# Attention and expert layer on 8 cores: context chunks shared by both DMA queues, fewer matmuls on ones, first-quarter additions together

## The diff under test

Five things change:

- The key weights, the context chunks and x are spread over both hardware queues (SyncE's and ScalarE's). Each context chunk goes in two column halves, one on each queue. ScalarE issues the last three of its loads after it has split chunk 0.
- The matmuls on ones go from 27 to 16.
- VectorE makes all four second-half additions of the first quarter before the third query's correction. The temperature operations move to the end of the attention.
- In the front, ScalarE and VectorE take the turned x before the second key tile, and ScalarE takes the second part of the value weights before the last two key tiles. The two shared PSUM banks change roles between queries and values.
- The high and low split of the seventh key tile moves from unit 14 to unit 15.

```diff
-WARM_HALF = 3
-WARM_LOW = (3, 2, 0)
-WARM_NEXT = (4, 3, 0)
+WARM_HALF = 1
+WARM_LOW = 3
...
-HIGH_KEY_UNITS = {14: 6, 17: 7}
+HIGH_KEY_UNITS = {15: 6, 17: 7}
...
-        query_bank = [out_ps, side_ps, side_ps, side_ps]
-        value_bank = [out_ps, out_ps, side_ps, out_ps, side_ps, out_ps]
+        query_bank = [side_ps, out_ps, out_ps, out_ps]
+        value_bank = [side_ps, side_ps, out_ps, side_ps, out_ps, side_ps]
...
+        def load_wk(eng, k):
+            eng.dma_start(w_raw[KEY][:, k, 0:KC], w_in_t[k * P:(k + 1) * P, E:E + KC]).then_inc(wk_loaded[k], 16)
+
+        def load_ctx(eng, k, f):
+            part = slice(SO[f], SO[f] + SH[f])
+            eng.dma_start(ctx_raw[:, k, part], ctx_t[k * P:(k + 1) * P, part]).then_inc(ctx_loaded[k + (k > 0 or f)], 16)
+
+        def load_x(eng, c):
+            eng.dma_start(x_in[:, c, :], x[c * TW:(c + 1) * TW, :]).then_inc(x_loaded, 16)
...
         def _(eng):                                        # SyncE
             eng.dma_start(mask_u8[:, :], mask.partition_broadcast(1)).then_inc(mask_loaded, 16)
-            for k in range(KT):
-                if k == 2:
-                    eng.dma_start(x_in[:, :, :], x.rearrange("(c t) e -> t c e", c=TC)).then_inc(x_loaded, 16)
-                eng.dma_start(w_raw[KEY][:, k, 0:KC], w_in_t[k * P:(k + 1) * P, E:E + KC]).then_inc(wk_loaded[k], 16)
-            eng.dma_start(ctx_raw[:, KT - 1, SH[0]:S], ctx_t[(KT - 1) * P:KT * P, SH[0]:S]).then_inc(ctx_loaded[KT], 16)
+            load_wk(eng, 0)
+            load_ctx(eng, 0, 1)
+            load_ctx(eng, 1, 1)
+            load_x(eng, 0)
+            load_wk(eng, 2)
+            load_ctx(eng, 2, 1)
+            load_ctx(eng, 3, 1)
             eng.dma_start(w_raw[QUERY][:, :, 0:2 * P], w_in_t[:, 0:2 * P].rearrange("(k p) e -> p k e", p=P))\
...
-            for f in range(2):                             # ScalarE
-                part = slice(SO[f], SO[f] + SH[f])
-                eng.dma_start(ctx_raw[:, 0, part], ctx_t[0:P, part]).then_inc(ctx_loaded[f], 16)
-            for k in range(1, KT - 1):
-                eng.dma_start(ctx_raw[:, k, :], ctx_t[k * P:(k + 1) * P, :]).then_inc(ctx_loaded[k + 1], 16)
-            eng.dma_start(ctx_raw[:, KT - 1, 0:SH[0]], ctx_t[(KT - 1) * P:KT * P, 0:SH[0]]).then_inc(ctx_loaded[KT], 16)
+            load_ctx(eng, 0, 0)
+            load_wk(eng, 1)
+            load_ctx(eng, 1, 0)
+            load_ctx(eng, 2, 0)
             for k in range(KT):
...
+                if k == 0:
+                    load_x(eng, 1)
+                    load_wk(eng, 3)
+                    load_ctx(eng, 3, 0)
...
             high_key(0)
-            high_key(1)
             for c in range(TC):
                 high_x(c)
+            high_key(1)
             high_wv(0)
-            for j in range(2, K_TILES):
+            for j in range(2, 4):
                 high_key(j)
             high_wv(1)
+            for j in range(4, K_TILES):
+                high_key(j)
...
-            for j in range(2):                             # VectorE
-                low_key(j)
+            low_key(0)
             for c in range(TC):
                 low_x(c)
-            for j in range(2, K_TILES):
+            for j in range(1, K_TILES):
                 low_key(j)
...
-            for h in range(HG - 1):
+            for h in range(HG):
                 add(h, 1)
             low_query(2)
-            eng.wait_ge(temp_loaded, 16)
...             # t_neg, t_abs, inv_t: now after the last unit
             for w in range(UNITS):
                 q, h = divmod(w, HG)
                 first, second = SLOT_ADDS[h]
-                add_in_slot(w, *first)
+                if w:
+                    add_in_slot(w, *first)
...
                 for n, (a, c) in enumerate(PASSES):        # TensorE, first_keys
-                    if n == 1:
-                        keep_warm(WARM_LOW[k])
+                    if k == 0 and n == 1:
+                        keep_warm(WARM_LOW)
...
-                keep_warm(WARM_NEXT[k])
...
             def query(g):
+                if g < 2:
+                    eng.wait_ge(k_ready, g + 1)
                 if g == 0:
-                    eng.wait_ge(k_ready, 2)
                     eng.wait_ge(xt_ready, TC)
```

More of the change, by code:

```diff
@@ L511, in _ @@
                     part = slice(SO[f], SO[f] + SH[f]) if k == 0 else slice(0, S)
-                    eng.wait_ge(ctx_loaded[f if k == 0 else k + 1], 32 if k == KT - 1 else 16)
+                    eng.wait_ge(ctx_loaded[f if k == 0 else k + 1], 32 if k else 16)
                     nc.scalar.activation(ctx_hi[:, k, part], ctx_raw[:, k, part], ACT.Copy).then_inc(ctx_hi_ready, 1)
+                if k == 0:
+                    load_x(eng, 1)
+                    load_wk(eng, 3)
+                    load_ctx(eng, 3, 0)
             def high_wq(i):
@@ L869, in _ @@
             nc.vector.tensor_scalar(scaled_bq[:, :], bias_col[:, 0:NG], SCALE, None, ALU.mult).then_inc(scaled_bq_ready, 1)
-            eng.wait_ge(x_loaded, 16)
+            eng.wait_ge(x_loaded, 16 * TC)
             for c in range(TC):
@@ L928, in _ @@
             widen(NG * TC - 1)
+            eng.wait_ge(temp_loaded, 16)
+            nc.vector.tensor_scalar(t_neg[:, :], temp_col[:, :], -1.0, 0.1, ALU.mult, ALU.max).then_inc(temp_step, 1)
+            eng.wait_ge(temp_step, 1)
+            nc.vector.tensor_tensor(t_abs[:, :], temp_col[:, :], t_neg[:, :], ALU.max).then_inc(temp_step, 1)
+            eng.wait_ge(temp_step, 2)
+            nc.vector.reciprocal(inv_t[:, :], t_abs[:, :]).then_inc(inv_t_ready, 1)
+            eng.wait_ge(iota_ready, 1)
             y_low(0, 0)
@@ L1084, in prototype_norms @@
             def prototype_norms():
-                eng.wait_ge(v_ready, ST - 1)
+                eng.wait_ge(v_ready, ST)
                 eng.wait_ge(pt_sq_ready, 3)
```

## What the kernel has to compute

```
B, T, S, E, heads, D = 8, 224, 750, 512, 16, 32          # float32; ctx: (8, 750, 512), bias: (224, 750)
xn = layernorm(x)
q, k, v = xn @ Wq.T + bq, ctx @ Wk.T + bk, ctx @ Wv.T + bv
scores  = (q * D**-0.5) @ k.T + bias                       # per head
scores  = where(mask, NEG_INF, scores)
x = x + (softmax(scores) @ v) @ Wo.T + bo
xf = layernorm(x)
w  = softmax(-dist(xf, 32 prototypes) / max(|temp|, 0.1)); top 2 of w, renormalized
x = x + sum over the 2 picked experts: weight * (A_i @ (B_i @ xf) + bias_i)     # rank 16
```

## The kernel as it stood

| | us |
|---|---|
| time, median of 3 runs | 134.92 (133.21 to 135.79) |
| profiled execution, its own time | 133.59 |
| its span on core 0, shown here | 131.8 (cores: 127.9 to 131.8) |
| TensorE (PE) busy | 123.1 (93%) |
| VectorE (DVE) busy | 87.1 (66%) |
| ScalarE (ACT) busy | 72.7 (55%) |
| GpSimd (POOL) busy | 49.8 (38%) |

### Profiler output for the unedited kernel

The page is one execution under the profiler, slowest core; times in us unless marked ns, Lnnn a source line. Parts: engine busy times, 40 slices in busy tenths (PEclk is TensorE's granted clock), DMA queues, the critical chain, the costliest instruction groups (busy, mean ns, idle before and its releaser), DMA issues.

```text
span 131.8 us, 3162 instructions; the slowest of 8 cores (127.9 to 131.8 us)
## 1 busy us (share of the span) xinstructions
PE 123.1 (93%) x1179; PEld 101.6 (77%) x1179; DVE 87.1 (66%) x285; ACT 72.7 (55%) x166; POOL 49.8 (38%) x78
## 2 busy tenths in 40 slices
PE   6999999998599999999999979999999899999991
PEld 6899988975498878878887858687777777786790
DVE  0034883979726677657566496599888965578761
ACT  0730649980916467477494392679767856142300
POOL 6200207499619990000000000796059941556100
PEclk9999999999977999999999999999999999999999
DMA  4999999904920009000000000000810000000022
GB/s 82 213 272 265 285 226 259 240 19 135 320 70 2 0 15 291 17 0 0 0 5 0 5 2 0 5 0 0 259 67 0 5 0 2 5 0 2 0 67 72
DMA packets 7281, 10.57 MB, mean 80 GB/s; under 512 B 1185, under 2 KB 3970, under 8 KB 7266
## 3 DMA queue, kind: packets, MB, share of 16 engines
q1 hardware_dynamic: 6514, 9.03, 25.3%
q10 hardware_dynamic: 720, 1.34, 3.8%
q0 software_dynamic: 32, 0.01, 0.3%
HBM read 9.92 MB, written 0.46 MB: 79 GB/s over the span
## 4 chain that ended last, share of the span: by engine, by line
PE 50%; POOL 18%; DMA 16%; ACT 6%; DVE 4%; issue 3%; SPq 2%; DVEq 0%; POOLq 0%
DMA w_flat<-in_w_in_t 11%; PE prob_ps L1121 9%; PE out_ps L1059 7%; PE score_ps L1106 5%; PE side_ps L1059 5%; DMA w_flat<-in_fa_t 4%; POOL w_lo L335 4%; POOL w_first L335 4%; PE out_ps L1138 4%; PE side_ps L1032 4%; POOL w_lo L405 3%; PE side_ps L966 3%; ACT kh_flat L456 3%; PE out_ps L1190 2%; PE side_ps L1190 2%
## 5 line engine op out<-in xcount | busy, mean ns | idle before, releaser
L471 ACT ACTIVATE scores<-scores,neg_max 112x750 f32<-112x750 f32 x32 | 29.3, 916 | 6.2 <-DVE neg_max L668 6.2
L1121 PEld LDWEIGHTS prob_ps<-ident,scores 112*125 112x125 f32 x192 | 25.7, 192 | 6.2 <-issue 2.9
L1121 PE MATMUL prob_ps<-ident,scores 112*125 112x112 f32 x192 | 28.8, 283 | 1.6 <-DVE ctx_flat L707 0.9
L668 DVE CUSTOM_DVE_ANT_0 scores<-score_ps,bias_sb,half_max 112x374 f32<-112x374 f32 x32 | 18.3, 602 | 4.0 <-PE score_ps L1106 4.0
L668 DVE CUSTOM_DVE_ANT_0 scores<-score_ps,bias_sb 112x376 f32<-112x376 f32 x32 | 16.4, 543 | 1.4 <-PE score_ps L1106 1.3
L333 POOL TENSOR_SCALAR w_first<-w_flat 128x512 fp32r<-128x512 f32 x4 | 2.5, 636 | 33.7 <-PE side_ps L1032 33.7
L707 DVE COPY probs<-prob_ps 125x336 f32<-125x336 f32 x20 | 10.1, 505 | 6.1 <-PE prob_ps L1121 6.1
L483 ACT ACTIVATE probs<-prob_ps 125x336 f32<-125x336 f32 x20 | 8.9, 446 | 3.1 <-PE prob_ps L1121 2.9
L335 POOL TENSOR_TENSOR w_lo<-w_flat,w_hi 128x512 fp32r<-128x512 f32 x8 | 10.3, 1283 | 0.7
L983 PE MATMUL prob_ps<-ones 128*112 128x112 f32 x54 | 8.6, 323 | 1.1 <-DVE ones L631 1.1
L983 PEld LDWEIGHTS prob_ps<-ones 128*112 128x112 f32 x54 | 8.4, 237 | 1.1 <-DVE ones L631 1.1
(11 more groups left out here) (221 smaller groups left out, 295.3 us busy)
## 6 DMA issues: line engine op xcount, KB each, us to landing
w_flat<-in_w_in_t SPq DMA_DIRECT2D x5, 256.0 KB, 14.1
w_flat<-in_w_in_t SPq DMA_DIRECT2D x2, 512.0 KB, 14.9
w_flat<-in_w_out_t SPq DMA_DIRECT2D x1, 1024.0 KB, 5.7
w_flat<-in_fb_t SPq DMA_DIRECT2D x1, 1024.0 KB, 6.6
w_flat<-in_fa_t SPq DMA_DIRECT2D x1, 1024.0 KB, 5.8
x_in<-in_x SPq DMA_DIRECT2D x2, 448.0 KB, 8.8
w_flat<-in_w_in_t SPq DMA_DIRECT2D x4, 192.0 KB, 9.5
ctx_flat<-in_ctx_t ACTq DMA_DIRECT2D x2, 375.0 KB, 9.2
```

Source lines behind the costliest of these rows:

```text
L471: nc.scalar.activation(scores[:, w % NSC, :], scores[:, w % NSC, :], ACT.Exp, bias=neg_max[:, w:w + 1], scale=-1.0, accum_out=sums[:, w:w ...
L668: nc.vector.tensor_tensor_reduce(out=scores[:, w % NSC, cols], in0=score_bank[h][0:TW, 0:SH[f]], in1=bias_sb[:, QUARTERS[q][1], cols], sca ...
L1121: last = nc.tensor.transpose(prob_ps[j][0:SW, s * TW:(s + 1) * TW], scores[:, w % NSC, (BT * j + s) * SW:(BT * j + s + 1) * SW], ident[0:T ...
```

## On the chip

Run time went up by 4.1%.

The change made the kernel slower. It takes 139.34 us (median of 10 runs, 137.96 to 140.29) against 134.24 us before (10 runs, 132.23 to 135.79). The ratio is 1.041, with a 95% interval of 1.034 to 1.048. In some executions the cores of one die run at a lower clock for the whole span and take over 10 us more; those are left out here, and the ratios compare undisturbed executions alone, so they are not quite the quotients of the medians. The prediction was 132.4 us, in a range of 130.0 to 135.0.

The account below looks back on a forecast made before the run. TensorE is busy nearly all the time from 36 us, so the front before the second quarter's scores decides. Terms 1.3 + 0.4 + 0.4 + 0.2 + 0.3 = 2.6 us off 134.9 gave 132.4 us, range 130.0 to 135.0.

Parts of the forecast that it names:

- behind the same bytes on a busy DMA: Front: the query weights, still taken by ScalarE ahead of x, arrive only at 18.89 us; spreading the loads got 0.4 us.
- spreading the loads brings chunk 2 earlier: Front: loads shared over both queues should bring context chunk 2 earlier, a gain of 0.4 us.
- core 7 was as long as core 0 without a clock dip: At 36 to 40 us: the reason to count 0.4 us, not 1.0 us, for less clock dip.
- The counter-case: Front: 11 fewer matmuls on ones, slow chunks, TensorE idle until x, clock at 1.2 GHz; 3 to 5 us lost, near 137.
- All four additions ahead of the third query's correction: Before the second quarter's scores: the last addition runs near 34.2 us, cutting TensorE's 1.49 us wait to some 0.2; gain 1.3.
- the third query's own wait: Before the third query: value splits that begin earlier may close TensorE's short wait, 0.2 us.
- The clock dip behind the old wait: At 36 to 40 us, after the addition wait: without that idle part of the granted clock's dip goes, 0.4 us.
- The pile-up at unit 14: Near unit 14: moving the key split out relieves a pile-up where TensorE idles 0.89 us; 0.3 us comes back.

## Afterwards

### Why the prediction was wrong

**The main cause: three loads are issued too late.** The change lets ScalarE issue half of x, the key weights of chunk 3 and half of its context only after it has split chunk 0, at 8.2 to 9.2 us instead of in the first 4 us. By then SyncE has issued the loads of the stages that follow (the first query weights, 512 KB, are issued at 5.67 us). The half chunk issued at 9.24 lands at 19.41; in the kernel before, chunk 3 was being split at 16.08. With those three issue lines alone moved up ahead of the wait, and all else of the change kept, the kernel took 131.75 us instead of 139.34. The DMA view of 10 to 13 us (core 0, q10 is ScalarE's queue, q1 SyncE's; packets, MB, share of 16 engines), in the changed kernel and then with the early issue, shows it:

```profile
q1 hardware_dynamic: 743, 0.89, 97.6%
q10 hardware_dynamic: 36, 0.07, 9.2%
```

```profile
q10 hardware_dynamic: 290, 0.42, 51.8%
q1 hardware_dynamic: 323, 0.44, 51.3%
```

The engines are full in both cases. In the first they carry mostly what is not needed yet: SyncE's loads ahead of the query weights add up to 1.39 MB, and 1.13 MB had moved by 10 us, so of the 0.89 MB some 0.6 MB is for later stages (an estimate, from the queue's total and the sizes in the order of issue). The Trainium skill, in "DMA: Bandwidth & Descriptors", section "Issuing engines are not separate DMA queues", says that loads from all issuing engines run on the same 16 DMA engines and interleave; by that rule, a second queue brings no bandwidth of its own. The rows agree on the bandwidth: with early issue 0.42 + 0.44 = 0.86 MB in 3 us, and 0.89 + 0.07 = 0.96 MB with late. They do not show the interleaving at once: in 10 to 12 us of the changed kernel SyncE's queue moved 0.66 MB and ScalarE's nothing, though its three loads had been issued.

**The step that failed: "behind the same bytes on a busy DMA" was taken to mean "at the same time".** The prediction held that spreading the loads brings chunk 2 earlier and leaves the rest as it was, and gave 0.4 us for it. Chunk 2's context was indeed split at 11.6 to 12.7 us instead of 13.5 to 14.9, but at the cost of x and chunk 3: with their loads issued early it was split at 13.3 to 15.2. The text looked only at which bytes go before the query weights, and not at the wait that stands ahead of ScalarE's last issues, although the diff shows it. Chunk 3 came 3 to 7 us later, and the first query went from 24.14 to 30.39 us on core 0. The term was not mis-sized; its sign was wrong.

**What multiplied the delay was not in the sum at all.** VectorE's program runs in order, and the root of the variance is refined behind chunk 3's low split. Late data push it into GpSimd's split of the query weights. One step of 0.16 us then takes 2.31 us, until that split ends, with x and the last low key weights behind it. With the refinement moved ahead of the split of chunk 3, and the loads still late, the kernel took 136.35 us, so 3.0 us of the 7.6 (139.34 - 131.75) come from this collision. The profile before held a sign of it: the prediction noted that core 7 was as long as core 0 without a clock dip, and there the refinement's last step took 2.19 us inside GpSimd's split, on the other cores 0.16 us. The Trainium skill, in "SBUF — State Buffer", section "SBUF: two separate sides", says that a VectorE operation with two SBUF inputs and a GpSimd operation take a shared port pair as an exclusive lock for the whole instruction. The trace agrees: the step multiplies two SBUF tiles, begins at 21.34 us inside GpSimd's split, and ends at 23.65 us, the split at 23.64.

**The counter-case named the symptom.** The prediction's way to the other side was fewer matmuls on ones, TensorE idle until x comes, a clock at its 1.2 GHz level (a granted clock of 0.50) over the last keys and queries, and near 137 us. TensorE did idle and the clock did fall. On core 4, the slowest, it was 0.75 in 24 to 28 us and 0.50 in 28 to 32 us, where before it was 1.00:

```profile
24.00:28.00 4.00, 1.49 (x5) 1.52 (x6) 2.26 (x5) 1.63 (x3) 1.29 (x1) 0.75 0.47 110
28.00:32.00 4.00, 4.00 (x18) 3.92 (x17) 2.37 (x4) 2.76 (x6) 0.15 (x1) 0.50 0.00 0
```

(The columns are the busy time of PE, its weight load, DVE, ACT and POOL, then granted clock, DMA share and GB/s.) But its reason was wrong. With all 27 matmuls on ones back the kernel took 138.74 and 139.49 us, and with the few kept and the old loads back it took 131.61 us. With the few kept and only the issue moved up, no core is below 1.00 in 16 to 44 us. So these dips follow the waits for late data, and they are a part of the loss, not its cause; how large a part was not run by itself. The fewer matmuls on ones do show in an earlier dip, in 8 to 12 us, on five cores in the changed kernel, on one with them back and on none with the old loads; putting them back alone left the time as it was. The chance of 0.07 for slower was too low for a change that rearranges every load of the front.

**The gains came out near the forecast.** All four additions ahead of the third query's correction were to give 1.3 us: the stretch from the first quarter's scores to the second's went from 8.79 to 7.20 us, 1.6 us, of which 0.3 us is the third query's own wait (0.45 to 0.17 us), forecast at 0.2. The clock dip behind the old wait was to shrink: in 32 to 44 us the clock is 1.00 on all cores with the old loads back, where in the kernel before it fell below on five. The pile-up at unit 14 was to give 0.3 us, but a wait of 0.89 us made room for one of 0.79 us, so it gave 0.1 us. The rest of the change without the late issue, at 131.6 to 131.75 us, lies near the predicted 132.4 (the terms add up to 132.3), though its ratio to the kernel before, 0.990 (0.976 to 1.004), just includes no gain.

### What to carry to other kernels

When loads move between queues, write down for each when it is issued, what the issuing engine waits for ahead of it, and how much the other queue has in flight by then; the order of need holds only among loads that are issued in time. Here the DMA was full, and loads issued late by an engine that also computes landed 7.7 to 10.2 us after their issue on core 0, though little stood ahead of them on their own queue. On a full DMA, too, what comes earlier puts something else back: ask what. And before an in-order program is delayed by some microseconds, look for what runs on GpSimd in the stretch into which its small two-input steps would slide.

### What the runs showed of the hardware that was not expected

- A late load gets no early share. In the changed kernel ScalarE's first four loads (0.77 MB) had moved by 10 us, and its three late loads were issued at 8.19 to 9.24, yet in 10 to 13 us this queue moved only 0.07 MB against 0.89 of SyncE's; in 13 to 19.4 us it moved 0.54 MB against 1.19. Why its first packets come some 4 us after the issue no run here tells.
- A VectorE step on 112x2 elements with two SBUF inputs took 2.30 to 2.33 us in the changed kernel, where it began just inside a GpSimd operation of 2.35 us, and 0.16 us in the kernel before, where it did not. It works in the other direction too. GpSimd's power on 112x2 took 0.72 us on core 0 before, where it began with VectorE idle. It took 1.74 us in the changed kernel, where it began inside VectorE's low splits (which ended at 19.32, the power at 19.90), and 2.58 us with x alone late (19.78 and 20.35).
